# Transposing the normalized tiles on TensorE in float32 instead of by DMA

## The chip, the cores and the metric

The kernel runs on the 8 cores of one Trainium2 chip. Each core computes 4 of the 32 sequences and shares nothing with the others. The time is that of the slowest core, in microseconds (us) on the device. A core has the engines PE (TensorE), DVE (VectorE), ACT (ScalarE), POOL (GpSimd) and SP (SyncE); here SP and POOL issue DMAs. Each engine works its own instructions off in the order in which they stand, and semaphores tie the engines together.

## The reference

x is 32 x 2048 x 1024 in float32. The layer adds to x an attention part and a linear part, both of the normalized x:

```python
xn = _layernorm(x, axis=-1)
x = x + attn(xn) + ffn(xn)

# attn: 16 heads
q1, q2, k1, k2 = (xn @ W.T).reshape(B, T, H, 4)   # one each
L_q, L_k = exterior(q1, q2), exterior(k1, k2)     # 6 numbers a head, unit length
scores = einsum('bqhc,bkhc->bhqk', L_q, L_k @ J6.T) * 6 ** -0.5
attn = softmax(where(causal, scores, -inf))
v = (xn @ W_v.T + b_v).reshape(B, T, H, 64)
out = einsum('bhqk,bkhd->bqhd', attn, v).reshape(B, T, 1024) @ W_out.T + b_out

# ffn: complex linear map, W_real and W_imag unfolded from two small tensors
out_real = x_real @ W_real.T - x_imag @ W_imag.T + bias_real
out_imag = x_real @ W_imag.T + x_imag @ W_real.T + bias_imag
```

## The kernel before

A core goes through its 4 sequences ("batches" b = 0 to 3) in turn. A sequence has 16 tiles of 128 tokens. All matrix products with the normalized x need it with the features on the partitions, so the kernel keeps xnT, a bfloat16 array of 8 feature chunks of 128 by 2048 tokens.

For each tile, A1_tile loads 128x1024 of x into xstage (line 262, a DMA on SP), computes sum and sum of squares on DVE (lines 264 to 273), the reciprocal deviation on ACT (lines 275 and 277), and writes the normalized tile into xnstage (line 282, DVE), with the columns permuted: 1024 elements go out at a step of 32 elements. There is one xstage and one xnstage, so the next x load waits for line 282, and line 282 of the next tile for the readers of xnstage. A2_tile brings xnstage into xnT: eight 128x128 transposing DMAs issued by SP (line 291), on which SP first waits for line 282.

B1_chunk (line 302) and B2_chunk make the 6-component q and k from xnT for 512 tokens, V_group makes v for 4 heads (line 377), FFN_pass1 the linear part (lines 411 to 439). These and A2's new form use the PSUM tiles F6 and F7 ("F" in the rows).

Attention goes by C_pair: two heads, one query block of 512 tokens (w = 0 to 3), and the 4w + 4 key tiles up to it, one key tile a step. A step has two score matmuls on PE (S, line 502), one exponential on ACT (line 525), the causal mask on DVE for the last four key tiles (line 533), and two matmuls on PE with v (O, line 542). Scores run two steps ahead. After the block the reciprocal of the softmax sum is made on ACT from O's 65th row (lines 562 and 564), stored to DRAM by SP (rscr, line 569), read back to 64 partitions by SP (line 574), and DVE multiplies O by it into oT (line 580). This is emitted after the first two score pairs of the next block, and the next block's first O matmul waits for it, since there is one O.

Batch 0's A, B, V and linear parts run alone at the start, tile after tile. Those of batch b + 1 are put between the steps of batch b's attention by pace(): work items stand in a queue, and each step takes as many as keep to an even rate. For batches 1 to 3 A1 and A2 of one tile come off the queue three or four steps apart, all within the first two of the four head groups. After a batch's attention, what is left of the queue is worked off, and burst_outproj makes the output product (line 451) and adds it to y in DRAM. What is emitted first stands first on its engine: nothing is reordered.

## Time and profile before

| | us |
|---|---|
| median of 3 runs | 5185.01 |
| lowest, highest of the runs | 5180.59, 5207.22 |
| the profiled execution | 5176.84 |
| its span on the slowest core, core 5 | 5175.8 |
| spans of the other cores | 5148.8 to 5171.9 |

The profile is of one execution. Its page gives busy times, a chain of waits (followed back from the last instruction to what released each step), groups of instructions by line, and DMA issues. The timeline gives start and duration of each instruction, and in brackets how long its engine had been idle and what ended that. "SPq" is SP's queue, which only issues DMAs and waits. "PEld" is the weight load of a matmul. A float32 matmul of the program appears in the trace as two loads and two matmuls: line 217 has 16 records of its first form for 8 matmuls in the program.

### The profile page before, as it was taken

To read this page: it belongs to the slowest core of one execution; us is meant where nothing else is said; L and a number is where in the kernel's file an instruction comes from. 1 tells how busy PE (TensorE), PEld (TensorE's weight loads), DVE (VectorE), ACT (ScalarE), POOL (GpSimd) and SP (SyncE) were. 2 spreads that over 40 slices of the span, in tenths; PEclk is the share of its full clock that TensorE was granted. 3 is DMA by queue.
4 is the path that set the end of the run, shared out by engine and by line. 5 is a ranking of instruction groups with operands and counts; after the bars stand their busy time and mean duration, and the time that the engine had idled before them with its cause. 6 is when DMAs were issued, how large, how long until landed. Compare 5 with 4: busy or idle time off the path is not lost.

```text
span 5175.8 us, 35339 instructions; the slowest of 8 cores (5148.8 to 5175.8 us)
## 1 busy us (share of the span) xinstructions
PE 2788.0 (54%) x10016; PEld 881.4 (17%) x10016; DVE 1385.3 (27%) x2705; ACT 1477.3 (29%) x1729; POOL 129.5 (3%) x194
## 2 busy tenths in 40 slices
PE   1001664454565585444665584444665576666665
PEld 0000231111121141111221141111121132111112
DVE  0333343233222232333222232232222232111111
ACT  0000002443333201334433301433333301545550
POOL 3000000000000000000000000000000001000001
PEclk9855685555676686555676687555676578555558
DMA  7111032111210013111121004111121004000004
GB/s 76 35 36 30 0 98 57 34 34 39 68 61 25 11 22 61 34 40 33 61 66 33 13 9 68 38 33 35 56 68 43 7 3 67 13 13 13 13 13 67
DMA packets 170599, 197.06 MB, mean 38 GB/s; under 512 B 123680, under 2 KB 126888, under 8 KB 170416
## 3 DMA queue, kind: packets, MB, share of 16 engines
q1 hardware_dynamic: 114512, 121.52, 8.6%
q0 software_dynamic: 55904, 73.28, 7.6%
q8 instruction: 93, 1.52, 0.1%
q14 instruction: 90, 0.74, 0.0%
HBM read 114.36 MB, written 69.73 MB: 36 GB/s over the span
## 4 chain that ended last, share of the span: by engine, by line
PE 40%; DMA 21%; DVE 14%; ACT 9%; issue 8%; SPq 7%; DVEq 0%; POOL 0%; ACTq 0%; POOLq 0%
PE O L542 16%; DMA cdiv<-rscr 9%; SPq L291 7%; DMA y<-ost 7%; PE S L502 7%; PE F L377 5%; PE F L411 3%; DMA rscr<-cdiv 3%; ACT exps L525 3%; DVE oT L580 3%; ACT cdiv L564 2%; PE F L418 2%; DVE xnst L282 2%; ACT cdiv L562 2%; PE F L302 2%
## 5 line engine op out<-in xcount | busy, mean ns | idle before, releaser
L525 ACT ACTIVATE exps<-S 128x1024 bf16<-128x1024 f32 (+3 forms) x1280 | 1122.7, 894 | 2239.0 <-PE O L542 1498.2
L542 PE MATMUL O<-exps,vaug 128*65 128x512 bf16 (+3 forms) x2560 | 1077.7, 523 | 1009.8 <-DVE oT L580 619.3
L502 PE MATMUL S<-fqp,fkp 6*128 6x512 bf16 (+3 forms) x2560 | 636.7, 506 | 452.3 <-ACT exps L525 445.5
L542 PEld LDWEIGHTS O<-exps,vaug 128*65 128x65 bf16 x2560 | 235.1, 138 | 1468.7 <-issue 1449.4
L580 DVE TENSOR_TENSOR oT<-O,cdiv 64x512 bf16<-64x512 f32 x256 | 174.9, 683 | 1118.1 <-DMA cdiv<-rscr 1112.1
L533 DVE TENSOR_TENSOR exps<-exps,tri 128x256 bf16<-128x256 bf16 x512 | 152.7, 311 | 851.1 <-ACT exps L525 849.1
L502 PEld LDWEIGHTS S<-fqp,fkp 6*128 6x128 bf16 x2560 | 143.2, 98 | 1207.0 <-issue 1201.8
L451 PE MATMUL S<-wout,oT 128*128 128x512 bf16 x1024 | 250.1, 404 | 100.7 <-DVE ost L460 91.1
L377 PE MATMUL F<-wv,xnT 128*128 128x256 bf16 x2048 | 246.3, 279 | 0.4 <-DVE vaug L389 0.4
L282 DVE TENSOR_SCALAR xnst<-xst,stat 128x1024 bf16<-128x1024 f32 x64 | 167.4, 2615 | 122.2 <-ACT stat L277 108.4
L377 PEld LDWEIGHTS F<-wv,xnT 128*128 128x128 bf16 x2048 | 188.3, 99 | 63.6 <-issue 25.5
L324 PE MATMUL F<-qk,perm 64*96 64x512 f32 x64 | 54.9, 953 | 262.3 <-DVE qk L310 254.5
L562 ACT ACTIVATE cdiv<-O 1x1024 f32<-1x1024 f32 x128 | 130.2, 1017 | 166.9 <-PE O L542 166.9
L275 ACT ACTIVATE stat<-stat,cvec 128x1 f32<-128x1 f32 x64 | 18.8, 294 | 530.2 <-DVE stat L273 529.9
L352 ACT ACTIVATE scr<-F,cvec 16x512 f32<-16x512 f32 x32 | 21.6, 675 | 491.6 <-PE F L350 491.6
L302 PE MATMUL F<-xnT,wqk 128*128 128x512 bf16 x256 | 87.3, 516 | 136.3 <-DMA xnT<-xnst 129.6
L460 DVE COPY ost<-S 128x1024 f32<-128x1024 f32 x64 | 78.4, 1225 | 292.4 <-DMA y<-ost 267.9
L564 ACT ACTIVATE cdiv<-cdiv,cvec 1x1024 f32<-1x1024 f32 x128 | 146.8, 1147 | 11.8
L264 DVE TENSOR_TENSOR scr<-xst 128x1024 f32<-128x1024 f32 x64 | 78.2, 1222 | 251.3 <-DMA xst<-x 251.0
L451 PEld LDWEIGHTS S<-wout,oT 128*128 128x128 bf16 x1024 | 102.2, 103 | 247.3 <-issue 150.0
L387 DVE TENSOR_TENSOR vaug<-F,bvbc 128x256 bf16<-128x256 f32 x256 | 109.3, 427 | 129.8 <-PE F L377 129.7
L426 DVE TENSOR_TENSOR ost<-F,ballbc 128x512 f32<-128x512 f32 x64 | 44.3, 692 | 313.7 <-PE F L411 309.7
(68 smaller groups left out, 1752.9 us busy)
## 6 DMA issues: line engine op xcount, KB each, us to landing
y<-ost POOLq DMA_DIRECT2D x128, 512.0 KB, 5.3
xst<-x SPq DMA_DIRECT2D x64, 512.0 KB, 4.0
x2st<-x SPq DMA_DIRECT2D x64, 512.0 KB, 4.3
cdiv<-rscr SPq DMA_DIRECT2D x128, 256.0 KB, 3.7
xnT<-xnst SPq DMA_TRANSPOSE x512, 2.3
wv<-wvT POOLq DMA_DIRECT2D x8, 256.0 KB, 17.8
wout<-woutT POOLq DMA_DIRECT2D x8, 256.0 KB, 18.3
tascr<-qk SPq DMA_DIRECT2D x16, 128.0 KB, 1.7
```

Of the source, the lines that this page charges most:

```text
L282: xn_s = vS.inc(VE.tensor_scalar(pi_out_ap(xnstage[:]), xstage[:], stat[:, 2:3], stat[:, 7:8], OP.subtract, OP.mult))
L291: dtr.inc(SY.dma_start(xnT[:, c * 2048 + tt * 128: c * 2048 + tt * 128 + 128], xnstage[:, c * 128:(c + 1) * 128], transpose=True), 16)
L302: ins = TE.matmul(FB[mt][:, 0:512], wqk_sb[:, kc * 256 + mt * 128: kc * 256 + mt * 128 + 128], xnT[:, kc * 2048 + ch * 512: kc * 2048 + ch ...
L377: ins = TE.matmul(Fb[:, 0:256], xnT[:, kc * 2048 + tt * 128: kc * 2048 + tt * 128 + 128], wv_sb[:, kc * 1024 + g * 256: kc * 1024 + g * 25 ...
L411: ins = TE.matmul(F6[:, 0:512], lhsT, rhs, start=(kc == 0), stop=(kc == 7))
L451: ins = TE.matmul(Pp[:, half * 512:half * 512 + 512], oT[:, pt * 2048 + tt * 128: pt * 2048 + tt * 128 + 128], wout_sb[:, pt * 1024 + half ...
L502: tS.inc(TE.matmul(S_ps[:, ss * 1024 + j * 512 + soff: ss * 1024 + j * 512 + 512], fk_pad[32 * m4:32 * m4 + 6, kt * 128:kt * 128 + 128], f ...
L525: sS.inc(SE.activation(e_out, e_in, AF.Exp))
L542: ins = TE.matmul(O4[:, j * 512 + off:(j + 1) * 512], vaug[:, kt * 1040 + h * 65: kt * 1040 + h * 65 + 65], exp_sb[:, ss * 1024 + j * 512 ...
L562: sS.inc(SE.activation(cdiv[32:33, 0:1024], O4[64:65, 0:1024], AF.Ln))
L564: r_s = sS.inc(SE.activation(cdiv[0:1, 0:1024], cdiv[32:33, 0:1024], AF.Exp, scale=cvec[0:1, 3:4]))
L580: vS.inc(VE.tensor_tensor(oT[rr:rr + 64, pt * 2048 + w * 512: pt * 2048 + w * 512 + 512], O4[0:64, j * 512:j * 512 + 512], cdiv[0:64, j * ...
```

## The change

xnstage becomes float32. A2_tile no longer issues DMAs: PE transposes the eight 128x128 pieces against the float32 identity idt, four into F6 and four into F7, and DVE copies each of the two PSUM tiles into xnT, which stays bfloat16 (four runs of 128 elements, a chunk apart). The waits on the DMA semaphore dtr become waits on the semaphores of PE and DVE: the transposes wait for line 282 and for the last readers of F6 and F7, the copies for the transposes, the next tile's line 282 for the transposes, and the users of xnT for the second copy.

```diff
--- before.py
+++ after.py
@@ -154,7 +154,7 @@
         fk_pad = sb("fkp", [128, 2048], BF16)
         exp_sb = sb("exps", [128, 2048], BF16)
         xstage = sb("xst", [128, 1024], F32)
-        xnstage = sb("xnst", [128, 1024], BF16)
+        xnstage = sb("xnst", [128, 1024], F32)
         x2stage = sb("x2st", [128, 1024], F32)
         ostage = sb("ost", [128, 2 * 1024], F32)
         cdiv = sb("cdiv", [64, 1024], F32)
@@ -277,7 +277,7 @@
             rstd_s = sS.inc(SE.activation(stat[:, 7:8], stat[:, 6:7], AF.Exp, scale=cvec[:, 2:3]))
             sS.wait(VE, rstd_s)
             vS.wait(VE)
-            dtr.wait(VE, stx.get("xn_r_d", 0))
+            tS.wait(VE, stx.get("xn_r", 0))
             dx2.wait(VE)
             xn_s = vS.inc(VE.tensor_scalar(pi_out_ap(xnstage[:]), xstage[:], stat[:, 2:3],
                                            stat[:, 7:8], OP.subtract, OP.mult))
@@ -286,16 +286,23 @@
 
         def A2_tile(b1, tt):
             xn_s = stx["a_xn"]
-            vS.wait(SY, xn_s)
-            for c in range(8):
-                dtr.inc(SY.dma_start(xnT[:, c * 2048 + tt * 128: c * 2048 + tt * 128 + 128],
-                                     xnstage[:, c * 128:(c + 1) * 128], transpose=True), 16)
-            stx["xn_r_d"] = dtr.n
-            stx["xnT_tile"][tt] = dtr.n
+            for half in range(2):
+                Fb = FB[half]
+                vS.wait(TE, max(xn_s, stx["f_r"][half]))
+                sS.wait(TE, stx["f_rs"][half])
+                for c4 in range(4):
+                    c = half * 4 + c4
+                    tS.inc(TE.transpose(Fb[:, c4 * 128:(c4 + 1) * 128],
+                                        xnstage[:, c * 128:(c + 1) * 128], idt_sb[:]))
+                stx["f_w"][half] = tS.n
+                tS.wait(VE, stx["f_w"][half])
+                out_ap = mkap(xnT[:], (half * 4) * 2048 + tt * 128, [[2048, 4], [1, 128]])
+                stx["f_r"][half] = vS.inc(VE.tensor_copy(out_ap, Fb[:, 0:512]))
+            stx["xn_r"] = tS.n
+            stx["xnT_tile"][tt] = stx["f_r"][1]
 
         def B1_chunk(b1, ch):
-            dtr.wait(TE, stx["xnT_tile"][4 * ch + 3])
-            vS.wait(TE, max(stx["f_r"][0], stx["f_r"][1]))
+            vS.wait(TE, max(stx["xnT_tile"][4 * ch + 3], stx["f_r"][0], stx["f_r"][1]))
             sS.wait(TE, max(stx["f_rs"][0], stx["f_rs"][1]))
             for mt in range(2):
                 for kc in range(8):
@@ -370,8 +377,7 @@
             for tt in range(NT):
                 p = tt % 2
                 Fb = FB[p]
-                dtr.wait(TE, stx["xnT_tile"][tt])
-                vS.wait(TE, stx["f_r"][p])
+                vS.wait(TE, max(stx["f_r"][p], stx["xnT_tile"][tt]))
                 sS.wait(TE, stx["f_rs"][p])
                 for kc in range(8):
                     ins = TE.matmul(Fb[:, 0:256],
@@ -393,10 +399,9 @@
             vS.wait(SY, stx["x2_r"])
             dx2.inc(SY.dma_start(x2stage[:], x_d[b1, tt * 128:(tt + 1) * 128, :]), 16)
             dx2s = dx2.n
-            dtr.wait(TE, stx["xnT_tile"][tt])
-            vS.wait(TE, max(stx["f_r"][0], stx["f_r"][1]))
+            vS.wait(TE, max(stx["f_r"][0], stx["f_r"][1], stx["xnT_tile"][tt]))
             sS.wait(TE, max(stx["f_rs"][0], stx["f_rs"][1]))
-            dtr.wait(VE, stx["xnT_tile"][tt])
+            vS.wait(VE, stx["xnT_tile"][tt])
             tS.wait(VE, stx.get("neg_r", 0))
             for kc in range(4):
                 vS.inc(VE.tensor_scalar(negscr[:, kc * 128:(kc + 1) * 128],
```

The next rows are SP's in the first stage before: after the tascr stores of the set-up, an x load and eight transposes for each tile.

```order
L225 DMA tascr<-qk 128x256 x16
L262 DMA xst<-x 128x1024
L291 DMA_TRANSPOSE xnT<-xnst 128x128 x8
L262 DMA xst<-x 128x1024
L291 DMA_TRANSPOSE xnT<-xnst 128x128 x8
L262 DMA xst<-x 128x1024
```

And those of the changed kernel, from the same place to the start of batch 0's attention.

```order
L225 DMA tascr<-qk 128x256 x16
L262 DMA xst<-x 128x1024 x16
L400 DMA x2st<-x 128x1024 x16
L262 DMA xst<-x 128x1024
L574 DMA rscr<-cdiv 1x1024
```

The 16 x loads now follow each other directly. Line 400 is the former line 394 (the x load of the linear part).

These are SP's rows at the start of batch 0's attention before: an x load and the eight transposes of a tile, then the two DMAs of a block's reciprocals, rscr and cdiv.

```order
L262 DMA xst<-x 128x1024
L291 DMA_TRANSPOSE xnT<-xnst 128x128 x8
L569 DMA rscr<-cdiv 1x1024
L574 DMA cdiv<-rscr 64x1024
L262 DMA xst<-x 128x1024
L569 DMA rscr<-cdiv 1x1024
L574 DMA cdiv<-rscr 64x1024
L291 DMA_TRANSPOSE xnT<-xnst 128x128 x8
L262 DMA xst<-x 128x1024
L291 DMA_TRANSPOSE xnT<-xnst 128x128 x8
```

And now (lines 574 and 579 are the former 569 and 574).

```order
L262 DMA xst<-x 128x1024
L574 DMA rscr<-cdiv 1x1024
L579 DMA cdiv<-rscr 64x1024
L262 DMA xst<-x 128x1024
L574 DMA rscr<-cdiv 1x1024
L579 DMA cdiv<-rscr 64x1024
L262 DMA xst<-x 128x1024
```

The eight transposes of the first tile stood ahead of rscr, those of the second behind cdiv, those of the third ahead of the next rscr; none is left.

On PE, the end of the first query block there and the start of the next, before (O and S matmuls).

```order
L502 MATMUL S<-fqp,fkp 128x128 x2
L542 MATMUL O<-exps,vaug 65x384 x2
L542 MATMUL O<-exps,vaug 65x256 x2
L542 MATMUL O<-exps,vaug 65x128 x2
L502 MATMUL S<-fqp,fkp 128x512 x6
L542 MATMUL O<-exps,vaug 65x512 x2
```

And now (507 and 547 are the former 502 and 542, 295 is the transposes).

```order
L507 MATMUL S<-fqp,fkp 128x128 x2
L547 MATMUL O<-exps,vaug 65x384 x2
L547 MATMUL O<-exps,vaug 65x256 x2
L547 MATMUL O<-exps,vaug 65x128 x2
L295 MATMUL F<-idt,xnst 128x128 x8
L507 MATMUL S<-fqp,fkp 128x512 x6
L547 MATMUL O<-exps,vaug 65x512 x2
```

The first tile's eight transposes stand behind the block's last O matmul and ahead of the next block's scores. On PE again, a block further on, before.

```order
L542 MATMUL O<-exps,vaug 65x128 x2
L502 MATMUL S<-fqp,fkp 128x512 x6
L542 MATMUL O<-exps,vaug 65x512 x2
L502 MATMUL S<-fqp,fkp 128x512 x2
L542 MATMUL O<-exps,vaug 65x512 x2
L502 MATMUL S<-fqp,fkp 128x512 x2
```

And now.

```order
L547 MATMUL O<-exps,vaug 65x128 x2
L507 MATMUL S<-fqp,fkp 128x512 x6
L547 MATMUL O<-exps,vaug 65x512 x2
L507 MATMUL S<-fqp,fkp 128x512 x2
L547 MATMUL O<-exps,vaug 65x512 x2
L295 MATMUL F<-idt,xnst 128x128 x8
L507 MATMUL S<-fqp,fkp 128x512 x2
L547 MATMUL O<-exps,vaug 65x512 x2
```

The second tile's transposes stand between an O and an S matmul inside the block. The tiles go on like this in turn: of the 16 of a batch, 8 have their transposes at the end of a block and 8 inside one.

In the first stage PE's order changes too: where the q/k projection of the first 512 tokens (line 302, now 309) came first, behind line 217's matmuls of the set-up, the 128 transposes of all 16 tiles now stand between the two. The copy that follows the projection on DVE (line 310, now 317) stands behind the last tile's line 282 in both.

## Rows read from the trace of the kernel before

**Rows 1.** Page: busy time of the engines; chain that ended last, by line.

```profile
PE 2788.0 (54%) x10016; PEld 881.4 (17%) x10016; DVE 1385.3 (27%) x2705; ACT 1477.3 (29%) x1729; POOL 129.5 (3%) x194
...
PE O L542 16%; DMA cdiv<-rscr 9%; SPq L291 7%; DMA y<-ost 7%; PE S L502 7%; PE F L377 5%; PE F L411 3%; DMA rscr<-cdiv 3%; ACT exps L525 3%; DVE oT L580 3%; ACT cdiv L564 2%; PE F L418 2%; DVE xnst L282 2%; ACT cdiv L562 2%; PE F L302 2%
```

**Rows 2.** Chain that ended last, by line: 0:500, then 797:1290 us.

```profile
by line: SPq L291 28.5%; DMA xst<-x 12.2%; DVE xnst L282 7.9%; DMA tascr<-qk 7.9%; issue 7.3%; DVE scr L264 3.9%; DVE stat L267 3.9%; PE F L217 3.8%; DVE stat L265 3.7%; POOL wr L233 2.5%; POOL wi L233 2.2%; DMA sbc<-c_sbc 2.1%; DVE qk L223
...
by line: PE O L542 21.6%; SPq L291 15.4%; DMA cdiv<-rscr 12.8%; PE S L502 9.5%; issue 7.5%; DVE xnst L282 4.3%; DMA rscr<-cdiv 4.3%; DVE oT L580 3.7%; DVE stat L267 3.0%; DVE scr L264 2.9%; DVE stat L265 2.8%; ACT exps L525 2.2%; DMA y<-ost
```

**Rows 3.** Windows of two stages: length, busy times, granted clock, DMA share, GB/s.

```profile
797.00:1290.00 493.00, 231.52 (x677) 52.52 (x675) 160.63 (x252) 185.21 (x226) 0.53 (x1) 0.51 0.14 38
...
4374.00:5069.00 695.00, 444.77 (x1300) 97.39 (x1300) 96.01 (x216) 351.70 (x384) 0.00 (x0) 0.50 0.04 13
```

**Rows 4.** Timeline, first stage: start, duration, instruction, idle before it.

```profile
131.37 1.23 DVE L264 TENSOR_TENSOR scr<-xst 128x1024 f32<-128x1024 f32 x1 [41.94 <-DMA xst<-x]
...
154.80 1.23 DVE L264 TENSOR_TENSOR scr<-xst 128x1024 f32<-128x1024 f32 x1 [13.98 <-DMA xst<-x]
...
162.88 10.07 SPq L291 DMA_TRANSPOSE xnT<-xnst  x8
173.06 0.50 SPq L262 DMA_DIRECT2D xst<-x  x1
177.12 1.23 DVE L264 TENSOR_TENSOR scr<-xst 128x1024 f32<-128x1024 f32 x1 [14.31 <-DMA xst<-x]
...
462.61 1.23 DVE L264 TENSOR_TENSOR scr<-xst 128x1024 f32<-128x1024 f32 x1 [14.00 <-DMA xst<-x]
...
470.53 1.66 DVE L310 COPY qk<-F 128x512 f32<-128x512 f32 x2
...
504.10 6.38 PE L302 MATMUL F<-xnT,wqk 128*128 128x512 bf16 x16 [1.11 <-DVE lkn L364]
```

**Rows 5.** Groups by line on DVE: busy us, mean ns; idle before.

```profile
L282 DVE TENSOR_SCALAR xnst<-xst,stat 128x1024 bf16<-128x1024 f32 x64 | 167.4, 2615 | 122.2 <-ACT stat L277 108.4 <-ACT exps L525 13.8
...
L264 DVE TENSOR_TENSOR scr<-xst 128x1024 f32<-128x1024 f32 x64 | 78.2, 1222 | 251.3 <-DMA xst<-x 251.0
...
L482 DVE CAST fkp<-S 128x512 bf16<-128x512 f32 x64 | 41.7, 687 | 7.4 <-PE S L476 7.1
```

**Rows 6.** Lines 217 and 302 on PE: ns min/median/max, first and last start.

```profile
L217 PEld LDWEIGHTS F<-qk,scr x16: 280/306/333, 20.6 to 58.2; 4*128 4x128 f32 x16
L217 PE MATMUL F<-qk,scr x16: 626/694/762, 20.6 to 58.6; 4*128 4x256 f32 x16
...
L302 PEld LDWEIGHTS F<-xnT,wqk x256: 97/147/152, 218.4 to 4183.6; 128*128 128x128 bf16 x128
```

**Rows 7.** Timeline, shared stage: end of a block with transposes ahead of rscr.

```profile
882.72 9.79 SPq L291 DMA_TRANSPOSE xnT<-xnst  x8
...
884.75 0.40 PE L542 MATMUL O<-exps,vaug 128*65 128x128 bf16 x2 [0.60 <-DVE exps L533]
...
892.72 0.35 SPq L569 DMA_DIRECT2D rscr<-cdiv  x1
...
897.79 1.40 DVE L580 TENSOR_TENSOR oT<-O,cdiv 64x512 bf16<-64x512 f32 x2 [13.19 <-DMA cdiv<-rscr]
```

**Rows 8.** Timeline, shared stage: rscr ahead of the transposes; steps in mid-block.

```profile
972.24 0.39 PE L542 MATMUL O<-exps,vaug 128*65 128x128 bf16 x2 [7.38 <-DVE exps L533]
...
975.22 0.24 SPq L569 DMA_DIRECT2D rscr<-cdiv  x1
...
980.11 1.40 DVE L580 TENSOR_TENSOR oT<-O,cdiv 64x512 bf16<-64x512 f32 x2 [8.01 <-DMA cdiv<-rscr]
...
981.66 1.03 PE L542 MATMUL O<-exps,vaug 128*65 128x512 bf16 x2 [4.81 <-DVE oT L580]
...
984.32 1.02 ACT L525 ACTIVATE exps<-S 128x1024 bf16<-128x1024 f32 x1 [0.51 <-PE O L542]
...
984.69 1.06 PE L542 MATMUL O<-exps,vaug 128*65 128x512 bf16 x2
```

## The prediction

> **What bounds the kernel now.** I read the page's busy line first: no engine is near full (PE 54%, DVE 27%, ACT 29% of the span), so the time is in chains of waits, and a change is worth what it takes out of a chain [rows 1]. The chain of waits for the whole program then shows where a DMA-issuing queue stands in it: the issue of the transposing DMAs on SP (line 291) is 7% of the span [rows 1]. The same view by stage says where: 28.5% of the first 500 us and 15.4% of the stretch from 797 to 1290 us, in which batch 1 is normalized beside batch 0's attention [rows 2]. The windows tell the stages apart: in that stretch, the first of three alike, the DMA share is 0.14; the fourth attention stretch, from 4374 us, has no tile to normalize and a share of 0.04 [rows 3]. Two stages thus have to be worked out: a first one that runs alone, and three that share PE, ACT, DVE and SP with attention.
>
> **First stage, 16 tiles one after another.** The timeline shows a strict cycle: statistics and normalization on DVE from 154.80 us, after 8.08 us the first transpose on SP (162.88), 10.07 us in which SP issues eight of them, then at 173.06 the next x load, with which DVE starts again 4.06 us later, at 177.12 [rows 4]. From the first start (131.37) to the sixteenth (462.61) are 15 cycles of 22.08 us. After the change no transpose stands between the normalization and the x load on SP: 8.08 + 4.06 = 12.14 us, if the eight PE transposes (T8 below) and the last copy fit beside the x load. A copy costs 0.69 us by the nearest rows, 128x512 casts out of PSUM [rows 5]; the first one hides under the second four transposes. T8 + 0.69 and some 0.1 for the hand-over stay below 4.06 as long as T8 is under 3.3 us. Gain 15 x (22.08 - 12.14) = 149 us.
> At the end of this stage something comes out of cover. Before, the q/k projection of chunk 0 (line 302) needed only the first four tiles, ran at 218 us, and its copy (line 310) followed the last normalization at once, at 470.5 us [rows 4, 6]. Now its 16 matmuls stand on PE behind all 128 transposes, so after the last normalization come T8 and then 6.38 us of projection, as the same 16 matmuls took for chunk 1 [rows 4]. With T8 = 2.7 that is 9.1 us back: 140 us net.
>
> **T8, eight float32 transposes of 128x128 on PE.** The trace has none. The nearest row with a 128-column float32 weight load is line 217: 306 ns for the load [rows 6]. If each transpose is one load and one shorter matmul beside it, T8 = 8 x 0.306 + about 0.3 for the last matmul = 2.7 us, my value, since that row has this operand's width and type. From below: bfloat16 loads of 128 columns take 147 ns [rows 6], 8 x 0.147 = 1.2 us. From above: line 217 leaves two records for each float32 matmul (16 for the 8 in the program's order), so a transpose may need two loads, 16 x 0.306 + 0.3 = 5.2 us; and if nothing overlaps, the two records end to end, 2 x 0.694 = 1.39 us for each, make T8 = 11.1.
> The Trainium skill speaks for both: its page "FP8 and Floating Point Precision" (TensorE Precision Notes) says that true FP32 goes through the array in four passes, and "TensorE: Matmul & The Clock Gate" (Terms) that the transpose mode is four times faster for FP32. The two line-217 records agree with the first for ordinary matmuls, no row shows the second; by the first the sum would be that of the two-load rival below, by the second that of my forecast.
>
> **The three shared stages, 16 tiles each.** Tiles alternate, as the order on PE shows: tile 0, 2, 4, ... of a batch has its transposes at the end of a head pair's query block, tile 1, 3, ... in the middle of one.
> Even tiles (8 per batch, 24): SP's eight transposes (882.72 to 892.5) stand ahead of the store of the softmax reciprocals, rscr. The block's last O matmul ends at 885.15 (884.75 + 0.40), the store is issued at 892.72, 7.57 us later [rows 7]. Where the transposes stand behind it, the same step takes 2.59 us (972.63 to 975.22), the two ACT steps between [rows 8]. DVE's division and PE's next O matmul hang on it: from the last O matmul to the division 12.64 us (to 897.79) against 7.48 (to 980.11). Gain 24 x 5.0 = 120 us. This is less than the 76 us per stage (15.4% of 493) that the chain gives to SP, because under it lies a second path only 5 us shorter: mask, last O matmul, the two ACT steps. The new PE transposes fall into the same wait. The ordinary chain leaves them 7.48 us from the last O matmul to the division, and transposes and second copy, which now stand ahead of the division on DVE, are done T8 + 0.85 = 3.6 us after that matmul. Cost 0 up to T8 = 6.6.
> Odd tiles (24): SP's transposes held up nobody, so nothing is gained. PE, however, is the bound there: its O matmuls have no idle time before them, while ACT's exponential takes 1.02 us and idles 0.51 for PE, 1.53 a step [rows 8]. Eight transposes push all that follows: 24 x 2.7 = 65 us. Their copies (1.4 us on DVE) lie beside the next steps, which are two or more away from a causal mask. PE waits for no normalization at these places: in all 48 tiles it ended 2.4 us or more before PE came by, as where SP, which waits for it too, starts at 882.72 and PE gets there at 885.15 [rows 7]; the masks, behind it on DVE and ahead of PE, keep it so at the even tiles, the statistics on ACT, ahead of the exponentials, at the odd ones.
>
> **The normalization's write in float32.** Line 282 takes 2615 ns for 1024 elements scattered at a step of 32 elements, while a pass over 1024 contiguous ones takes 1222 [rows 5]. Float32 doubles bytes and step. I leave it at 2615, its own row. Bounds: 1222, and twice, 5230. It is 7.9% of 500 us plus three times 4.3% of 493 us of the chain, 39.5 + 63.6 = 103 us [rows 2]; so 55 us gained or 103 lost.
> The Trainium skill, "SBUF — State Buffer" (Door 1), has lines of 16 bytes and a penalty for each access that goes to a new one; by that rule the float32 write, whose every element does so too, keeps its time. The two rows fit it, but none tells the step from the type.
>
> **Sum.** The profiled execution took 5176.8 us (span 5175.8); 140 + 120 - 65 = 195 us less is 4982. The median of the runs is 8 us above that execution, so 4990.
>
> **Rivals.**
> 1. The write gets cheaper because a 4-byte element fills a word: for it, 2615 ns is more than one cycle per element by the contiguous row; against it, the step doubles. 4990 - 55 = 4935.
> 2. Two loads per transpose, T8 = 5.2. For it the two records of line 217; against it that a transpose only moves data. First stage: cycle 8.08 + 5.2 + 0.79 = 14.07, 15 x 8.01 - 11.6 = 108; even 120; odd -125: 103 us gained, 5082.
> 3. The even tiles pay as well, because scores and exponentials of the next block slip by T8 and PE's remaining wait of 4.81 us doesn't take it up: 24 x 2.7 = 65 us, 5055. The working of the even tiles speaks against it.
> 4. Slower: PE, at half clock here (0.51 in the shared stage, nearly all at the 1.2 GHz level [rows 3]), works the transposes off one by one. T8 = 11.1: first stage cycle 8.08 + 11.1 + 0.79 = 19.97, 15 x 2.11 - 17.5 = 14; even 24 x (12.64 - 11.95) = 17; odd -266: 235 us lost, 5420. From T8 = 7.4 it decides: 15 x 5.8 - 13.8 = 73, even 24 x 4.4 = 105, odd -178, together 0.
> 5. The write costs 5230 ns: 5093.
>
> **How the numbers follow.** Chances: forecast 0.53 (T8 of 1.2 to 3.3 gives 4952 to 5007), rival 1 0.24, rival 2 0.11, rival 3 0.04, rival 5 0.04, rival 4 0.04. The time is the forecast's, 4990. The range, 4910 to 5085, takes in rival 1 with a short T8 and rival 2, and leaves out 4 and 5. A measurement of this kernel tells 0.5% (26 us) from no change, and all cases but rival 4 are more than that below 5185: faster 0.94; within 0.5%, for T8 near 7.4, 0.02; slower 0.04.
>
> **What would show it.** Right: DVE cycles of about 12 us from 131 us on, with no transposing DMA; in each shared stage 16 divisions whose rscr store follows ACT by 0.2 us; PE's wait before O at 5 us after even tiles; groups of eight transposes of 2.7 us inside odd blocks with no wait before them; line 282 at 2.6 us; stages some 18 us shorter each ((120 - 65) / 3). Wrong: an eight-group well over 3.3 us, DVE waiting for PE in the first stage, divisions that start no earlier, or PE waiting for the normalization.

## The result, and the profile after

The changed kernel takes 4857.62 us (median of 10 runs, 4843.24 to 4881.85) against 5178.75 (10 runs, 5169.18 to 5207.22): a ratio of 0.9379, 95% interval 0.9357 to 0.9402. The gain is 321 us; 195 were forecast, and the time lies 52 us below the lower end of the range. The profiled execution took 4850.9 us, its span is 4849.9.

From the changed kernel's page first the busy line of the engines (as in [rows 1]), then the chain by line for 631 to 1066 us, in which batch 1 is normalized beside batch 0's attention (as in [rows 2]; the view ends where the line does):

```profile
PE 2855.9 (59%) x10528; PEld 979.3 (20%) x10528; DVE 1387.2 (29%) x2833; ACT 1474.9 (30%) x1729; POOL 129.4 (3%) x194
```
```profile
by line: PE O L547 23.5%; DMA cdiv<-rscr 14.5%; PE S L507 9.3%; issue 8.2%; ACT exps L530 7.5%; DMA rscr<-cdiv 4.7%; ACT cdiv L569 4.3%; DVE oT L585 4.0%; ACT cdiv L567 3.8%; DVE stat L267 3.4%; DVE scr L264 3.3%; DVE stat L265 3.1%; PE F L
```

SP's transposes, which held 15.4% of this stage's chain, are gone from it. Line 282, which held 4.3%, has 0.1% left, and the transposes on PE (line 295) hold 2.9%, both behind the end of the line shown. The groups by line say why (as [rows 5]: busy us, mean ns, idle before):

```profile
L295 PE MATMUL F<-idt,xnst 128*128 128x128 f32 x512 | 121.4, 417 | 177.8 <-DVE xnst L282 177.8
...
L295 PEld LDWEIGHTS F<-idt,xnst 128*128 128x128 f32 x512 | 103.4, 223 | 195.9 <-issue 194.8
...
L282 DVE TENSOR_SCALAR xnst<-xst,stat 128x1024 f32<-128x1024 f32 x64 | 80.2, 1252 | 120.4 <-PE S L507 61.5 <-ACT stat L277 45.9 <-ACT exps L530 13.1
```

The write takes 1252 ns where it took 2615, and each transpose has one load and one matmul, 512 of each. The first stage, by DVE's timeline (columns as in [rows 4]; PE's row stands between):

```profile
148.40 1.22 DVE L264 TENSOR_TENSOR scr<-xst 128x1024 f32<-128x1024 f32 x1 [0.53 <-DMA xst<-x]
...
153.81 1.25 DVE L282 TENSOR_SCALAR xnst<-xst,stat 128x1024 f32<-128x1024 f32 x1 [1.09 <-ACT stat L277]
156.51 0.69 DVE L300 CAST xnT<-F 128x512 bf16<-128x512 f32 x1 [1.45 <-PE F L295]
157.36 0.69 DVE L300 CAST xnT<-F 128x512 bf16<-128x512 f32 x1 [0.16 <-PE F L295]
158.55 1.23 DVE L264 TENSOR_TENSOR scr<-xst 128x1024 f32<-128x1024 f32 x1 [0.50 <-DMA xst<-x]
```
```profile
155.31 1.94 PE L295 MATMUL F<-idt,xnst 128*128 128x128 f32 x8 [8.24 <-DVE xnst L282]
```

From 148.40 to 158.55 a cycle is 10.15 us, and T8 is 1.94. DVE waits 0.50 us for x behind the last copy: the load still ends last, as forecast.

An even tile at a block's end, which answers to [rows 7]:

```profile
652.82 0.40 PE L547 MATMUL O<-exps,vaug 128*65 128x128 bf16 x2 [0.60 <-DVE exps L538]
...
653.05 1.94 PE L295 MATMUL F<-idt,xnst 128*128 128x128 f32 x8
...
655.80 0.25 SPq L574 DMA_DIRECT2D rscr<-cdiv  x1
661.23 1.40 DVE L585 TENSOR_TENSOR oT<-O,cdiv 64x512 bf16<-64x512 f32 x2 [5.45 <-DMA cdiv<-rscr]
...
662.78 1.04 PE L547 MATMUL O<-exps,vaug 128*65 128x512 bf16 x2 [5.35 <-DVE oT L585]
```

The store follows the last O matmul (ended 653.22) by 2.58 us, was 7.57; the division by 8.01, was 12.64. The transposes lie inside this time. An odd tile in mid-block, which answers to the steps of [rows 8]:

```profile
688.68 1.06 PE L547 MATMUL O<-exps,vaug 128*65 128x512 bf16 x2
689.54 1.91 PE L295 MATMUL F<-idt,xnst 128*128 128x128 f32 x8
691.38 0.61 PE L507 MATMUL S<-fqp,fkp 6*128 6x512 bf16 x2
691.92 0.62 PE L547 MATMUL O<-exps,vaug 128*65 128x512 bf16 x2
692.47 0.39 PE L507 MATMUL S<-fqp,fkp 6*128 6x512 bf16 x2
692.79 0.62 PE L547 MATMUL O<-exps,vaug 128*65 128x512 bf16 x2
693.80 0.39 PE L507 MATMUL S<-fqp,fkp 6*128 6x512 bf16 x2 [0.39 <-ACT exps L530]
```

The group costs PE 1.9 us, but behind it O takes 0.62 us in the place of 1.06, and PE begins to wait for ACT. The windows (columns as [rows 3]) show the clock: the first shared stage whole, the 10 us up to the end of this group, the 7 us behind it, and 10 us after these.

```profile
631.70:1058.40 426.70, 234.24 (x786) 74.81 (x784) 153.63 (x272) 180.36 (x222) 0.53 (x1) 0.55 0.11 32
682.00:691.90 9.90, 4.85 (x18) 2.31 (x16) 2.40 (x4) 2.33 (x3) 0.00 (x0) 0.50 0.27 79
692.00:698.70 6.70, 5.44 (x25) 1.58 (x26) 0.77 (x3) 4.90 (x5) 0.00 (x0) 1.00 0.01 2
699.00:709.00 10.00, 3.89 (x18) 2.44 (x16) 5.67 (x12) 3.37 (x7) 0.00 (x0) 0.50 0.00 1
```

Granted is 0.50 up to the group's end, then 1.00 (the 2.4 GHz level), then 0.50 again. This was in no step of the forecast.

### The profile page after: what moved, and what is told of

Its sections match the earlier page's. It is cut to its first block, busy times and chain, and to the rows that moved or that the text cites. A ratio compares the mean times of both kernels' runs of the same rounds, so it can differ in the third digit from the quotient of the medians.

```text
span 4849.9 us, 35963 instructions; the slowest of 8 cores (4792.8 to 4849.9 us)
## 1 busy us (share of the span) xinstructions
PE 2855.9 (59%) x10528; PEld 979.3 (20%) x10528; DVE 1387.2 (29%) x2833; ACT 1474.9 (30%) x1729; POOL 129.4 (3%) x194
## 4 chain that ended last, share of the span: by engine, by line
PE 43%; DMA 23%; DVE 14%; ACT 11%; issue 7%; POOL 1%; DVEq 0%; SPq 0%; ACTq 0%; POOLq 0%
PE O L547 17%; DMA cdiv<-rscr 10%; DMA y<-ost 7%; PE S L507 7%; PE F L383 5%; ACT exps L530 4%; PE F L416 3%; DMA rscr<-cdiv 3%; DVE oT L585 3%; ACT cdiv L569 3%; ACT cdiv L567 3%; PE F L423 2%; PE F L309 2%; DVE exps L538 1%; DVE stat L267 1%
## 5 line engine op out<-in xcount | busy, mean ns | idle before, releaser
L547 PE MATMUL O<-exps,vaug 128*65 128x512 bf16 (+3 forms) x2560 | 1048.2, 511 | 849.0 <-DVE oT L585 506.1
L507 PE MATMUL S<-fqp,fkp 6*128 6x512 bf16 (+3 forms) x2560 | 622.7, 495 | 423.9 <-ACT exps L530 417.1
L295 PE MATMUL F<-idt,xnst 128*128 128x128 f32 x512 | 121.4, 417 | 177.8 <-DVE xnst L282 177.8
L295 PEld LDWEIGHTS F<-idt,xnst 128*128 128x128 f32 x512 | 103.4, 223 | 195.9 <-issue 194.8
L300 DVE CAST xnT<-F 128x512 bf16<-128x512 f32 x128 | 88.2, 691 | 176.6 <-PE F L295 176.3
L416 PE MATMUL F<-wr,xnT 128*128 128x512 bf16 x256 | 103.9, 550 | 44.9 <-DVE negscr L407 44.9
```

The lines of the kernel that those rows point to most:

```text
L295: tS.inc(TE.transpose(Fb[:, c4 * 128:(c4 + 1) * 128], xnstage[:, c * 128:(c + 1) * 128], idt_sb[:]))
L416: ins = TE.matmul(F6[:, 0:512], lhsT, rhs, start=(kc == 0), stop=(kc == 7))
L507: tS.inc(TE.matmul(S_ps[:, ss * 1024 + j * 512 + soff: ss * 1024 + j * 512 + 512], fk_pad[32 * m4:32 * m4 + 6, kt * 128:kt * 128 + 128], f ...
L547: ins = TE.matmul(O4[:, j * 512 + off:(j + 1) * 512], vaug[:, kt * 1040 + h * 65: kt * 1040 + h * 65 + 65], exp_sb[:, ss * 1024 + j * 512 ...
```

## The experiments

Two measures are used beside the times, both means over the eight cores' traces; the last column is the mean span. The kernel before was run again beside each set of runs (medians of 5172 to 5185 us) and the ratios are to those runs, so a difference between runs of two sets is known to some 10 us; the first stage differs by up to 5 us between runs that leave it alone (162.5 to 167.1). Stages: the first runs from the first square (line 264) to the end of the sixteenth normalization; the three shared ones from a batch's first scatter matmul (its first attention work) to its third head group's, summed. Blocks: a query block (4, 8, 12 or 16 steps; w = 0 to 3) from its first to its last O matmul, and the wait behind it up to the next block's first, in the shared stages (12 blocks of each w on each core). In w = 0 and w = 2 an even tile's transposes stand at the end, in w = 2 and w = 3 an odd tile's stand in the middle.

| us | time | first stage | shared stages | all |
|---|---|---|---|---|
| before | 5179 | 340.9 | 1442.3 | 5160.6 |
| after | 4858 | 162.6 | 1279.4 | 4822.5 |
| e1_write_twice | 4897 | 178.9 | 1319.5 | 4876.1 |
| e2_before_pe | 5192 | 340.4 | 1455.0 | 5171.2 |
| e3_after_sp | 5127 | 318.2 | 1406.3 | 5119.0 |
| e9_write_alone | 5094 | 319.7 | 1390.1 | 5078.4 |
| e4_block_ends | 4787 | 163.0 | 1227.4 | 4773.5 |
| e10_stats_early | 4843 | 162.5 | 1281.4 | 4815.5 |
| e6_extra512 | 4907 | 167.0 | 1287.2 | 4877.0 |
| e7_extra256 | 4894 | 167.1 | 1284.2 | 4877.1 |
| e8_first_stage | 4737 | 111.6 | 1225.7 | 4713.0 |
| e11_stats_split | 4608 | 111.6 | 1099.3 | 4591.4 |

| length, and change of block / of the wait behind it | before | after | e2 | e9 | e4 | e10 |
|---|---|---|---|---|---|---|
| w = 0 | 10.25 | -1.37 / -5.28 | +0.03 / +0.10 | -1.37 / -0.05 | -1.34 / -5.27 | -1.38 / -5.35 |
| w = 1 | 16.58 | -1.42 / +0.19 | -0.01 / -0.02 | -1.37 / -0.07 | -2.16 / +0.24 | -2.17 / +0.14 |
| w = 2 | 22.26 | -1.62 / -5.26 | +0.05 / +0.25 | -1.38 / -0.12 | -4.78 / -5.29 | +0.27 / -5.43 |
| w = 3 | 21.64 | +1.02 / -0.07 | +0.56 / +0.04 | 0.00 / -0.14 | +0.04 / +0.11 | +0.39 / -0.10 |

**e1_write_twice.** The changed kernel, ahead of line 282:
```diff
+            vS.inc(VE.tensor_scalar(pi_out_ap(SCR[:, 0:1024]), xstage[:], stat[:, 2:3],
+                                    stat[:, 7:8], OP.subtract, OP.mult))
             xn_s = vS.inc(VE.tensor_scalar(pi_out_ap(xnstage[:]), xstage[:], stat[:, 2:3],
```
Expected: 

> The changed kernel, with the normalization's write done a second time (same form and strides, into a scratch tile that is free there, just ahead of the real one): each of the 64 tiles costs DVE 1.25 us more, which takes line 282's pair to 2.50 us, about the 2.62 of the kernel before. Theory (the cheaper write is a good part of what the forecast missed): the write is on the path in the first stage (15 x 1.25 = 19 us) and in the query blocks where masks stand behind it on DVE, three of four (36 x 1.25 = 45): +64 us over the changed kernel's 4858, so about 4920. Rival (it is hidden beside attention, and the missing gain is from somewhere else): +19 only, 4877. By the chain's share, as the forecast took it: +50, 4908.


Measured: 4897.23 us, ratio 0.9442 (0.9425 to 0.9459): 40 us more than the changed kernel by the medians, 53.6 by the traces. First stage +16.3, shared +40.1; w = 0 to 2 are 1.0 to 1.1 us longer each, w = 3 0.1. The places are the theory's; the price lies between it and the "hidden" rival, nearer the chain's share.

**e9_write_alone.** The kernel before; SP's transposes read a constant tile:
```diff
-        xnstage = sb("xnst", [128, 1024], BF16)
+        xnstage = sb("xnst", [128, 1024], F32)
...
-                                     xnstage[:, c * 128:(c + 1) * 128], transpose=True), 16)
+                                     tri_sb[:], transpose=True), 16)
```
Expected: 

> The kernel before, with one part of the change alone: the normalization writes float32, as in the changed kernel, and everything else stays, SP's transposing DMAs with their places and waits too; they read a constant tile in the place of the normalized x (so the numbers that follow from x are left out). Line 282 takes 1.25 us in the place of 2.62. Theory (the cheaper write is worth in the kernel before what e1_write_twice shows in the changed one, 16.3 us in the first stage and 40.1 in the shared ones for 1.25 us a tile): times 1.36/1.25, 18 + 44 = 62 us less, 5118. Rival (under the wait for SP it is hidden at the even tiles: only the first stage and the odd ones gain): 18 + 22 = 40 us less, 5140. Rival (a change of the granted clock or of the transposes brought that gain): 18 us less, 5163.


Measured: 5093.76 us, ratio 0.9849 (0.9827 to 0.9872), 78 us less by the ratio; by the traces 21.3 in the first stage and 52.2 in the shared ones. Line 282 of this run (ns min/median/max):
```profile
L282 DVE TENSOR_SCALAR xnst<-xst,stat x64: 1218/1255/1281, 140.1 to 3561.6; 128x1024 f32<-128x1024 f32 x64
```
So the cheaper write by itself, without PE's transposes and with SP's, gives the 1.37 us back in full in three of four blocks and nothing in w = 3, where no mask stands close behind it: more than the theory, and both rivals fall.

**e3_after_sp.** The changed kernel, at the start of A2_tile (x2stage is free there; FFN_pass1 waits for the landing):
```diff
+            vS.wait(SY, max(xn_s, stx["x2_r"]))
+            dtr.wait(SY)
+            dumt = x2stage[:].bitcast(BF16)
+            for c in range(8):
+                dtr.inc(SY.dma_start(dumt[:, c * 128:(c + 1) * 128], tri_sb[:], transpose=True), 16)
...
```
Expected: 

> The changed kernel, with the eight transposing DMAs of each tile put back on SP, but from a constant tile into a scratch tile that nothing reads. Theory (what they cost was SP's issue time, ahead of the next x load in the first stage and ahead of the reciprocals' store at the even tiles): first stage 15 x 10.1 to 10.6 = 151 to 159, even tiles 24 x 5.1 = 122, odd tiles 0: +273 to +281 us, 5131 to 5139. Rival (the cost was the wait for their landing, by the projections and the normalization that read or rewrite their tiles): nothing waits here, so at most the first stage's x load: 5017 or less. Rival (their traffic slows other transfers): over +300.


Measured: 5127.11 us, ratio 0.9887 (0.9873 to 0.9902), 269 us over the changed kernel: first stage +155.6, shared +126.9. Nothing reads these transfers, and for their landing SP alone waits, 1.1 us in all on the slowest core; so what the old transposes cost was SP's issue time, at the two places and within 7 us of the sizes that the forecast gave (149 and 120). The mean span grows by 296.5 us, 14 more than these two stages hold; where those come from was not tested.

**e2_before_pe.** The kernel before, at the end of A2_tile:
```diff
+            if b1 > 0:
+                for half in range(2):
+                    Fb = FB[half]
+                    vS.wait(TE, max(xn_s, stx["f_r"][half]))
+                    sS.wait(TE, stx["f_rs"][half])
+                    for c4 in range(4):
+                        tS.inc(TE.transpose(Fb[:, c4 * 128:(c4 + 1) * 128],
+                                            idt_sb[:], idt_sb[:]))
```
Expected: 

> The kernel before, with eight float32 transposes of a constant added on PE for each tile of batches 1 to 3, at the places where the changed kernel has its own; nothing reads them, and SP's transposing DMAs stay. T8 is 1.9 us in the changed kernel's trace. Theory (the even tiles' group is hidden in the wait behind SP, the odd ones' is paid, and the odd ones raise the granted clock for some microseconds, which gives 20 to 35 us back): 24 x 1.9 = 46 less 20 to 35: +10 to +26 us over 5179, with a granted clock of 0.53 to 0.55 in the shared stages where the kernel before has 0.50 to 0.51. Rival 1 (the clock gives nothing back): +46, 5225. Rival 2 (even tiles pay too): +92 less the clock's part, 5240 to 5271.


Measured: 5191.52 us, ratio 1.0016 (1.0002 to 1.003): 8 us more by the ratio; 12.8 more in the shared stages. Its first shared stage in the windows, granted clock 0.55 where [rows 3] has 0.51:
```profile
804.90:1292.50 487.60, 232.64 (x786) 74.95 (x784) 154.13 (x240) 180.42 (x222) 0.53 (x1) 0.55 0.14 36
```
At block ends the groups cost 0.10 and 0.25 us: hidden. In mid-block they cost 0.05 (w = 2) and 0.56 us (w = 3) on average, but 1.7 us each in the 19 and 30 of 96 blocks that saw no moment at 2.4 GHz. A straight line through each set falls by 0.20 (w = 2) and 0.33 us (w = 3) for each microsecond at 2.4 GHz; in the changed kernel by 0.23 and 0.34. So the transposes cost 24 x 1.7 = 41 us, and the clock gives 12 x (1.65 + 1.14) = 33 back. This is read from how the blocks differ; no run moves the clock alone. The theory holds at its lower end (10 us), by the ratio just under it.

**e4_block_ends.** The changed kernel, in pace(); the steps are those of one head pair (40), one tile at each block's end:
```diff
+                for k in range(4):
+                    for s_ in (1, 4, 5, 12, 15, 24, 30, 40):
+                        at[40 * k + s_] = 1
...
+                if b + 1 < nb and state["step"] <= 160:
+                    if state["step"] in at:
+                        w_, fn = q1.popleft()
+                        fn()
...
```
Expected: 

> The changed kernel, with the transposes of all tiles at the ends of query blocks (one tile for each block) and the statistics six steps earlier at two of the four places, so that the normalization is done by then. Theory (odd tiles pay T8 because they stand in the middle of a block; at a block's end it falls into the wait for the division): 24 x 1.9 = 46 us less, and the statistics no longer stand right ahead of the masks in two of four blocks, up to 24 x 1.5 = 36 us less; if the granted clock falls back to 0.50 in the shared stages, 20 to 35 us of this is lost: 4780 to 4840, likeliest 4820. Rival (the wait at the ends of the short and the longest blocks takes no transposes): no change or slower, 4858 to 4880.


Measured: 4787.27 us, ratio 0.9239 (0.922 to 0.9257), 70 us less than the changed kernel, at the better end of the range, although the clock fell back:
```profile
634.50:1043.30 408.80, 252.60 (x785) 74.04 (x784) 155.50 (x271) 182.66 (x224) 0.53 (x1) 0.51 0.11 32
```
Transposes at the ends of w = 1 and w = 3 cost 0.24 and 0.11 us, so every block's end hides them. The gain beyond T8 is mostly in w = 2 (-4.78, where the changed kernel has -1.62); what it comes from the next run tells.

**e10_stats_early.** e4_block_ends with two steps changed:
```diff
-                    for s_ in (1, 4, 5, 12, 15, 24, 30, 40):
+                    for s_ in (1, 4, 5, 14, 15, 24, 30, 34):
```
Expected: 

> The version with the transposes at block ends (median 4787), with the two odd tiles of each head pair transposed in mid-block again, at steps 14 and 34 as in the changed kernel; the statistics keep their earlier steps. It differs from that version in the transposes' place alone, and from the changed kernel (4858) in the statistics' steps alone. Theory (an odd group costs 1.7 us at the lower clock and brings part of it back by the clock): 24 x 1.7 = 41 less some 30, about +10 us over 4787: 4797, and the statistics' earlier steps are the larger part of the 70 us between 4858 and 4787. Rival (the transposes' place made the difference): 4840 to 4858.


Measured: 4842.78 us, ratio 0.936 (0.9337 to 0.9383). My theory fell: with the statistics at these steps, the place of the transposes makes 55 of the 70 us. (Transposes at block ends with the statistics at their old steps were not run.) The block table puts it into w = 2 (+0.27 against -4.78). ACT's row ahead of its statistics (line 275) there, in this run, then in e4_block_ends, then in the changed kernel:
```profile
686.25 0.30 ACT L275 ACTIVATE stat<-stat,cvec 128x1 f32<-128x1 f32 x1 [7.60 <-DVE stat L273]
```
```profile
692.45 0.29 ACT L275 ACTIVATE stat<-stat,cvec 128x1 f32<-128x1 f32 x1 [2.50 <-DVE stat L273]
```
```profile
809.56 0.29 ACT L275 ACTIVATE stat<-stat,cvec 128x1 f32<-128x1 f32 x1 [4.73 <-DVE stat L273]
```
The last copy on DVE in this run:
```profile
680.88 0.69 DVE L300 CAST xnT<-F 128x512 bf16<-128x512 f32 x1 [0.16 <-PE F L295]
```
ACT's queue holds its two small operations (lines 275 and 277) ahead of the next exponential, and they wait for DVE's statistics. With the group at step 14 and the statistics at 15, DVE first waits for PE and copies (to 681.57), then needs 4.6 us, and ACT idles 7.60 us, 5.1 more than without: the 5.05 us of w = 2.

**e5_write_forms.** The changed kernel, and behind its last store, for both types (o_ is a free tile in either) and s_ in (1, 2, 4, 8, 16, 32), three times:
```diff
+                    vS.inc(VE.tensor_scalar(mkap(o_, 0, [[1, s_], [s_, 1024 // s_]]), xstage[:],
+                                            stat[:, 2:3], stat[:, 7:8], OP.subtract, OP.mult))
```
Expected: 

> The changed kernel, and behind its last store the normalization's write alone on DVE, 1024 elements of each of 128 partitions into a free tile, in bfloat16 and float32 at steps of 1, 2, 4, 8, 16 and 32 elements, three times each; the profile gives each form's duration, the total says nothing. In the two kernels the write takes 2615 ns (bfloat16, step 32) and 1252 ns (float32, step 32). Theory (it is the type: a 2-byte element written apart from its neighbour costs twice, a 4-byte one doesn't): bfloat16 1.2 us or less at step 1 and 2.6 us from step 2 on; float32 1.25 us at all six. Rival (it is the step in bytes, with some threshold): bfloat16 is slow only from some larger step, and float32 is slow at the same number of bytes, half the elements; against it stands the 1252 ns at 128 bytes already, so then float32 slows nowhere and bfloat16 late.


Windows of this line alone (length, DVE busy, clock, DMA), three writes in each: bfloat16 at steps 1, 2, 4, 8, 16, 32, then float32 at the same.
```profile
4848.90:4851.66 2.76, 2.44 (x3) 0.50 0.00 0
4851.66:4854.55 2.89, 2.56 (x3) 0.50 0.00 0
4854.55:4859.15 4.60, 4.27 (x3) 0.50 0.00 0
4859.15:4867.13 7.98, 7.65 (x3) 0.50 0.00 0
4867.13:4874.75 7.62, 7.30 (x3) 0.50 0.00 0
4874.75:4882.60 7.85, 7.53 (x3) 0.50 0.00 0
4882.60:4885.37 2.77, 2.44 (x3) 0.50 0.00 0
4885.37:4888.13 2.76, 2.44 (x3) 0.50 0.00 0
4888.13:4892.03 3.90, 3.58 (x3) 0.50 0.00 0
4892.03:4895.98 3.95, 3.62 (x3) 0.50 0.00 0
4895.98:4899.75 3.77, 3.45 (x3) 0.50 0.00 0
4899.75:4903.50 3.75, 3.47 (x3) 0.50 0.00 0
```
Bfloat16: 0.81, 0.85, 1.42, then 2.55, 2.43, 2.51 us each. Float32: 0.81, 0.81, then 1.19, 1.21, 1.15, 1.16. Both theories are half right. The step matters, and in bytes: from 16 bytes between neighbours on (8 elements of bfloat16, 4 of float32) a write costs its most and further steps add nothing. At 8 bytes bfloat16 pays part of it (1.42), float32 nothing. But that most is 2.5 us for 2-byte elements and 1.2 for 4-byte ones; why, no run shows.

**e6_extra512 and e7_extra256.** e4_block_ends, behind each step where g < 2 or in the last batch (512 or 256 columns):
```diff
+                if g < 2 or b == nb - 1:
...
+                    TE.matmul(FB[kt % 2][:, 0:512], wqk_sb[:, 0:128], wqk_sb[:, 0:512],
+                              start=True, stop=True)
```
Expected with 512: 

> The version with the transposes at block ends (median 4787), with one more matmul without use on PE for every attention step of the stages that hold no projection (800 steps): bfloat16, 128x128 weights, 512 columns, constant operands, nothing reads it. Theory (PE's clock, 0.50 to 0.51 granted in these stages, is a price of its own, and work that fills the array raises it as the eight transposes did in mid-block): clock near 1.0; in the earlier traces a microsecond at the higher clock saved 0.20 to 0.33 us of a block, waits between blocks save nothing; of 1934 us some 200 to 390 go: 4400 to 4590. Rival (the clock stays at the lower level): the matmul costs 0.43 us a step where PE is the bound, +340: 5130. In between, if it rises in part.


Expected with 256: 

> As e6_extra512, with 256 columns instead of 512. Theory: if the clock rises as with 512, the shorter matmul leaves PE more room below ACT's 1.02 us a step, and the time is the same or up to 100 us lower than there: 4400 to 4590. Rival (the clock stays at the lower level): +0.21 x 800 = +170, 4960.


Measured: 4907.38 us, ratio 0.9485 (0.9453 to 0.9517), and 4894.23, 0.9463 (0.9431 to 0.9496): 120 and 107 us over e4_block_ends. The first shared stage with 512 columns:
```profile
642.50:1069.80 427.30, 274.21 (x946) 85.88 (x944) 155.19 (x272) 183.87 (x224) 0.53 (x1) 0.63 0.10 31
```
The clock rises in part (0.62 on average over the shared stages; 0.56 with 256), and the extra work costs more than it gives: between theory and rival, on the rival's side. What keeps the clock at its lower level in long blocks stays open.

**e8_first_stage.** e4_block_ends, and in the first stage:
```diff
-            A1_tile(0, tt)
-            A2_tile(0, tt)
+            A1_tile(0, tt, (lambda: A2_tile(0, tt - 1)) if tt else None)
+        A2_tile(0, NT - 1)
...
+            odd = b1 == 0 and tt % 2 == 1
+            xstage, dx = (x2stage, dtr) if odd else (xst0, dx0)
...
+            if mid is not None:
+                mid()
             sS.wait(VE, rstd_s)
```
Expected: 

> The version with the transposes at block ends (median 4787), and in the first stage x is loaded a tile ahead (odd tiles into the residual's tile, which is free then) and each tile's transposes and copies stand between the next tile's statistics and its normalization, in the wait for ACT. Theory (since SP's transposes are gone, a cycle of 10.2 us is some 7 us of work on DVE, the wait for x, T8 and copies): the wait for x and T8 go, cycle 7.2 to 8.1, 15 x 2.1 to 3.0 = 32 to 45 us less: about 4750. Rival (the wait for x is only replaced by that for the transposes): 15 x 0.7 = 11 us or less, 4776.


Measured: 4737.49 us, ratio 0.9148 (0.9125 to 0.9171), 50 us less; first stage 111.6 for 163.0. The theory holds and a little more: a cycle is 6.87 us, DVE's work and 0.25 us of wait:
```profile
205.39 1.23 DVE L267 TENSOR_TENSOR scr<-xst 128x1024 f32<-128x1024 f32 x1
...
209.65 1.29 DVE L305 CAST xnT<-F 128x512 bf16<-128x512 f32 x2
211.19 1.24 DVE L287 TENSOR_SCALAR xnst<-xst,stat 128x1024 f32<-128x1024 f32 x1 [0.25 <-DVE xnT L305]
212.26 1.20 DVE L267 TENSOR_TENSOR scr<-x2st 128x1024 f32<-128x1024 f32 x1
```

**e11_stats_split.** e8_first_stage, with A1_tile cut in two (a: x and statistics; b: ACT's two operations and the write; t: transposes), by steps within a head pair:
```diff
...
+                    if k:
+                        plan += [(o - 9, "a", 4 * k), (o + 1, "b", 4 * k)]
+                    plan += [(o + 4, "t", 4 * k),
+                             (o + 5, "a", 4 * k + 1), (o + 8, "b", 4 * k + 1), (o + 12, "t", 4 * k + 1),
+                             (o + 13, "a", 4 * k + 2), (o + 17, "b", 4 * k + 2), (o + 24, "t", 4 * k + 2),
+                             (o + 25, "a", 4 * k + 3), (o + 29, "b", 4 * k + 3), (o + 40, "t", 4 * k + 3)]
...
```
Expected: 

> The version with the transposes at block ends and the new first stage (median 4737), with each tile's normalization cut in two in the shared stages: x and the statistics on DVE at one step, ACT's two operations (lines 275 and 277 of the changed kernel) and the normalized write three to four steps later; for the first tile of a head pair the statistics stand in the pair before. Theory (what is left beside attention is ACT, which waits for DVE's statistics ahead of its exponentials, 2.5 us at the early places of e4_block_ends and 7.6 where a tile's copies stand ahead, with PE behind it): about 2.5 us at 16 places of each shared stage, less what DVE's statistics and the write still hold up: 24 to 40 us a stage, 70 to 120 us less in all: 4620 to 4665. Rival (DVE's own 4.6 us hold the masks up and PE just as long): 0 to 20 us less, 4717 to 4737.


Measured: 4608.11 us, ratio 0.8887 (0.8864 to 0.891), 129 us less than e8_first_stage and 250 less than the changed kernel: the fastest here. The stages give 42 us each, a little over the theory. ACT's idle time ahead of the first of its two operations falls from 247 to 20 us in the shared stages (mean of the cores). ACT's rows where the wait is gone:
```profile
662.55 1.02 ACT L539 ACTIVATE exps<-S 128x1024 bf16<-128x1024 f32 x1 [0.59 <-PE O L556]
663.60 0.29 ACT L282 ACTIVATE stat<-stat,cvec 128x1 f32<-128x1 f32 x1
663.98 0.29 ACT L284 ACTIVATE stat<-stat,cvec 128x1 f32<-128x1 f32 x1
664.18 1.00 ACT L539 ACTIVATE exps<-S 128x1024 bf16<-128x1024 f32 x1
```

## Why the prediction was wrong

The direction and the places were right, and the range missed because two terms were mis-sized, both to the same side. Each part but the tail has a run that holds it alone, and together they give the whole (us by the traces' means; measured in all: 4822.5 - 5160.6 = -338; the slowest core, which sets the time, gives -326):

| term | forecast | measured | from |
|---|---|---|---|
| first stage, SP gone | -149 | -156 | e3 |
| tail of the first stage | +9 | +5 | end of the last normalization to the first scatter |
| even tiles, SP gone | -120 | -127 | e3 |
| odd tiles' transposes (in e2, all tiles') | +65 | +13 | e2 |
| the write in float32 | 0 | -73 | e9 |
| sum | -195 | -338 | |

The parts add up a little worse stage by stage than the sum shows: -177 for -178 in the first stage, -166 for -163 in the shared ones. That the sums meet to the microsecond is luck: e3 as a whole holds 14 us more than its two terms, the two copies of a tile on DVE have no run of their own, and the tail's 5 us are no more than such a stretch differs by between runs.

- The step that failed is "I leave it at 2615, its own row". It was the largest miss, 73 of 143 us, and the row answered only for its own type. Rival 1 forecast the cheaper write, by "a 4-byte element fills a word", with a chance of 0.24, and e5 bears it out in so far as a far-apart 2-byte element costs twice a 4-byte one; why it does, no run shows. Its price of 55 us, the chain's share, was too low by a quarter: in e9 the whole 1.37 us comes back in three of four blocks.
- The sentence of the Trainium skill that I put beside it ("SBUF — State Buffer", Door 1: 16-byte lines, a penalty for each access that goes to a new one) is right about the distance from which the whole cost is paid, 16 bytes in both types in e5; it doesn't tell that bfloat16 pays part of it at 8 bytes already (1.42 us for 0.81), and it names no price. "Keeps its time" was my inference from it and false: 2508 ns against 1156 at step 32.
- Odd tiles, +13 for +65: T8 was 1.9 us, not 2.7 (19 us of the difference). The load of 306 ns was the wrong row: the transposes' own loads take 223, one for each, so the two-load rival is dead too. The rest, some 33 us, is the clock, which no step considered: I took 0.51 of the kernel before as given, and the added work raised it. The Trainium skill's "TensorE: Matmul & The Clock Gate" (Part 4: PE-mode transpose) says that transposes don't count as busy in the same way and don't bring the higher clock. The runs differ by place: with groups at block ends alone (e4_block_ends) the stages stay at 0.51, as the page would have it; with groups between matmuls, in mid-block, e2_before_pe and the changed kernel reach 0.55, with stretches at 2.4 GHz in 77 and 76 of the 96 blocks of w = 2.
- Right: the first stage's cycle (10.15 us is my 12.14 less 1.36 for the write and some 0.6), its limit by x, the 5 us of SP's lag at even tiles (5.28 and 5.26), PE's transposes hidden at block ends, and PE waiting for no normalization beside attention: line 295's 177.8 us of waits all lie in the first stage (51.55 at the first group, some 8.2 at each later one).
- What I said of odd tiles, "PE is the bound there", missed what e10_stats_early and e11_stats_split show: the larger loss beside attention is ACT waiting for the statistics in front of its exponentials. It was there before and after, so it moved no term of the sum; but it decides what a place in mid-block costs.

## What to carry to other kernels

When a change alters the type of a strided write, don't carry the old duration over: measure both types at that step, since here the 4-byte write was half as dear as the 2-byte one, and 1.4 us on a shared engine came back in full wherever the next instruction was waited for. Small operations that a full queue holds behind another engine's result cost that queue their whole wait: issue the producer some steps ahead of the consumer. Put PE work where PE waits anyway (here behind a block's last matmul), and read a queue's issue time as work of the instruction behind it.

## What the hardware showed that I had not expected

The pace of the float32 transposes follows the clock. Eight take 1.91 to 1.94 us where 0.50 is granted, and 1.06 where 1.00 is, as in e6_extra512 (its row, and the window around it):

```profile
748.79 1.06 PE L295 MATMUL F<-idt,xnst 128*128 128x128 f32 x8
...
748.70:749.90 1.20, 1.16 (x10) 0.86 (x8) 0.37 (x1) 0.93 (x1) 0.00 (x0) 1.00 0.00 0
```

The first stage's clock reads 1.00 in every window of the changed kernel, and yet it was the lower level. Up to the first projection (line 309, from 303.48 us) the trace has no record of the clock, and the windows count such time as 1.00. The first record, of 1.00, stands at 306.2 us. The projection's matmuls of 512 columns start 427 ns apart ahead of it and 216 ns apart behind it, though both stretches read 1.00 (PE, PEld, clock, DMA, of line 309 alone):

```profile
303.40:306.20 2.80, 2.72 (x7) 1.02 (x8) 1.00 0.00 0
306.20:308.20 2.00, 2.00 (x11) 0.78 (x8) 1.00 0.00 0
```

The first stage's groups of transposes, 1.94 us each, fit this: it is their time at 0.50. The kernel before shows the same at its first projection, with the first record at 223.0 us. So a 1.00 ahead of the first record is no reading, and the spacing of equal matmuls tells the level.

A DVE write of 1024 elements goes from 0.81 us side by side to 1.2 us (float32) or 2.5 us (bfloat16) with neighbours 16 bytes apart, and stays there at larger steps.
